# Row variances to inverse roots: bit guess on VectorE and Newton steps on GpSimd for tiles 3 to 9

## The edit

For the batches of tiles 3 to 5 and 6 to 9 there is no square root on ScalarE. VectorE adds the constant to the variance, halves it, and makes a first guess of the inverse root from its bits. GpSimd refines the guess by three Newton steps and makes the two derived values; each of its operations but the last two waits for the one before. ScalarE's normalisation of these tiles waits for GpSimd instead of VectorE. The batches of tile 0 and of tiles 1 to 2 are as before.

```diff
+ROOTED = 2
     for q, (a, b) in enumerate(BATCH):
-        at(8.3 + 1.7 * (b - 1) + 0.5, "sq", q)
-        at(8.3 + 1.7 * (b - 1) + 0.9, "rr", q)
+        if q < ROOTED:
+            at(8.3 + 1.7 * (b - 1) + 0.5, "sq", q)
+            at(8.3 + 1.7 * (b - 1) + 0.9, "rr", q)
+        else:
+            at(8.3 + 1.7 * (b - 1) + 0.5, "guess", q)
+            at(8.3 + 1.7 * (b - 1) + 0.6, "newton", q)
...
+                elif kind == "guess":
+                    q = slice(*BATCH[step[1]])
+                    half, shifted = MV[:, q, 1], RP1[:, q].bitcast(I32)
+                    dve.wait_ge(s_st, BATCH[step[1]][1])
+                    link(V.tensor_scalar(half, half, 1e-5, 0.5, ALU.add, ALU.mult))
+                    link(V.tensor_scalar(shifted, half.bitcast(I32), 1, None, ALU.arith_shift_right))
+                    V.tensor_scalar(RR[:, q].bitcast(I32), shifted, -1.0, float(0x5f3759df - 2 ** 22 - 2 ** 31), ALU.mult,
+                                    ALU.add).then_inc(s_guess, 1)
...
                 elif kind == "xn":
-                    act.wait_ge(s_rr, 1 + sum(i >= b for _, b in BATCH[:-1]))
+                    batch = sum(i >= b for _, b in BATCH[:-1])
+                    if batch < ROOTED:
+                        act.wait_ge(s_rr, batch + 1)
+                    else:
+                        act.wait_ge(s_rn, batch - ROOTED + 1)
...
+            turn = [0]
+
+            def settle(ins):
+                turn[0] += 1
+                ins.then_inc(s_newton, 1)
+                pool.wait_ge(s_newton, turn[0])
+
             for step in order:
                 kind = step[0]
-                if kind == "phi":
+                if kind == "newton":
+                    q = slice(*BATCH[step[1]])
+                    half, y, t = MV[:, q, 1], RR[:, q], NM[:, q]
+                    pool.wait_ge(s_guess, step[1] - ROOTED + 1)
+                    for _ in range(3):
+                        settle(G.tensor_tensor(t, y, y, ALU.mult))
+                        settle(G.tensor_tensor(t, t, half, ALU.mult))
+                        settle(G.tensor_scalar(t, t, -1.5, None, ALU.add))
+                        settle(G.tensor_tensor(y, y, t, ALU.mult))
+                    settle(G.tensor_tensor(t, MV[:, q, 0], y, ALU.mult))
+                    G.tensor_scalar(RP1[:, q], y, 1.0, None, ALU.add)
+                    G.tensor_scalar(NM[:, q], t, -1.0, None, ALU.mult).then_inc(s_rn, 1)
+                elif kind == "phi":
```

More of the change, by code:

```diff
@@ L468, in gnn_mix_moe @@
         s_hot, s_xz = sem("hot"), sem("xz")
+        s_guess, s_newton, s_rn = sem("guess"), sem("newton"), sem("rn")
         (s_link, s_w1h, s_w1s, s_w2s, s_nv, s_ns, s_nb, s_relu, s_h1h, s_h1s, s_xst, s_rstd, s_nm, s_sel, s_par, s_lgz, s_ohs, s_lq,
```

## What the kernel has to compute

```python
def _layernorm(x, axis=-1, eps=1e-05):
    m = jnp.mean(x, axis=axis, keepdims=True)
    v = jnp.var(x, axis=axis, keepdims=True)
    return (x - m) / jnp.sqrt(v + eps)

# x: (1250, 512) float32; src, dst: (20000,), dst ascending
xn = _layernorm(x, axis=-1)
x = x + gnn(xn, edges) + linear_attention(xn)     # q, k = elu(xn @ W + b) + 1
x = x + experts(_layernorm(x))
```

## The kernel as it stood

| what | value |
|---|---|
| median of three runs | 584.0 us (583.28 to 585.39) |
| span of the profiled execution | 581.2 us |
| TensorE matmul busy | 528.7 us (91%) |
| VectorE busy | 373.9 us (64%) |
| ScalarE busy | 247.9 us (43%) |
| GpSimd busy | 89.1 us (15%) |
| 20 to 26 us: TensorE / VectorE / ScalarE busy | 3.65 / 4.71 / 4.84 of 6 us |
| 26 to 32 us: TensorE / VectorE / ScalarE busy | 3.23 / 5.63 / 5.91 of 6 us |
| 32 to 40 us: TensorE / VectorE / ScalarE busy | 5.86 / 6.19 / 6.53 of 8 us |
| 40 to 50 us: TensorE / VectorE / ScalarE busy | 9.92 / 7.12 / 9.86 of 10 us |

### One profiled run, no edit

The page is one execution under the profiler, slowest core; times in us unless marked ns, Lnnn a source line. Parts: engine busy times, 40 slices in busy tenths (PEclk is TensorE's granted clock), DMA queues, the critical chain, the costliest instruction groups (busy, mean ns, idle before and its releaser), DMA issues.

```text
span 581.2 us, 8337 instructions
## 1 busy us (share of the span) xinstructions
PE 528.7 (91%) x2745; PEld 360.2 (62%) x2745; DVE 373.9 (64%) x1041; ACT 247.9 (43%) x498; POOL 89.1 (15%) x93
## 2 busy tenths in 40 slices
PE   1779999999999999999999999966898999999897
PEld 0335444455479888799999999853454444444345
DVE  4787787777876456448885322696655656564768
ACT  2889778677645434046664212351222122222110
POOL 4011111100000000000000000024143434354410
PEclk9989999999999999999999999987999999999999
DMA  8500000000020006091018212997899999999777
GB/s 305 185 1 2 1 1 1 1 1 0 2 73 0 1 1 218 0 358 69 1 60 339 73 56 70 425 350 231 304 394 417 417 417 417 413 419 413 284 267 290
DMA packets 31257, 105.70 MB, mean 182 GB/s; under 512 B 4912, under 2 KB 10033, under 8 KB 23404
## 3 DMA queue, kind: packets, MB, share of 16 engines
q1 hardware_dynamic: 21212, 86.09, 38.1%
q0 software_dynamic: 4880, 9.78, 4.6%
q10 hardware_dynamic: 5120, 9.26, 4.5%
HBM read 93.49 MB, written 17.84 MB: 192 GB/s over the span
## 4 chain that ended last, share of the span: by engine, by line
PE 63%; DMA 18%; DVE 10%; issue 6%; ACT 2%; DVEq 0%; POOL 0%; SPq 0%; POOLq 0%
DMA BIG<-xx_rows,TIDX 12%; PE PS L516 8%; PE PS L515 8%; PE PS L517 8%; PE PS L590 6%; PE PS L545 6%; PE PS L553 5%; DMA XG<-xx_rows,TIDX 5%; PE PS L619 4%; PE PS L620 4%; PE PS L732 3%; PE PS L579 3%; PE PS L805 2%; PE PS L790 2%; DVE BIG L1231 2%
## 5 line engine op out<-in xcount | busy, mean ns | idle before, releaser
L515 PE MATMUL PS<-ROUND 128*128 128x416 f32 (+3 forms) x232 | 83.8, 361 | 0.0
L516 PE MATMUL PS<-ROUND 128*128 128x416 f32 (+3 forms) x232 | 83.5, 360 | 0.0
L517 PE MATMUL PS<-ROUND 128*128 128x416 f32 (+3 forms) x232 | 83.4, 359 | 0.0
L805 PE MATMUL PS<-BIG 128*64 128x512 f32 x232 | 55.4, 597 | 8.4 <-DVE BIG L1213 7.3
L1038 DVE BATCH_NORM_STATS2 BST<-BIG 128x6 f32<-128x416 f32 (+1 forms) x36 | 20.7, 590 | 43.8 <-ACT BIG L1399 35.2
L939 DVE TENSOR_TENSOR BIG<-PS,BIG 128x280 f32 (+17 forms) x69 | 30.7, 445 | 24.7 <-PE PS L579 20.2
L619 PE MATMUL PS<-ROUND 128*128 128x416 f32 (+3 forms) x120 | 43.6, 363 | 2.3 <-DVE ROUND L955 1.8
L515 PEld LDWEIGHTS PS<-ROUND 128*128 128x128 f32 (+1 forms) x232 | 43.5, 188 | 2.6
L517 PEld LDWEIGHTS PS<-ROUND 128*128 128x128 f32 (+1 forms) x232 | 43.5, 188 | 2.5
L516 PEld LDWEIGHTS PS<-ROUND 128*128 128x128 f32 (+1 forms) x232 | 43.5, 188 | 2.4
L545 PE MATMUL PS<-BIG 128*128 128x512 f32 (+1 forms) x80 | 43.5, 657 | 0.7 <-ACT BIG L1291 0.7
(11 more groups left out here) (252 smaller groups left out, 954.5 us busy)
## 6 DMA issues: line engine op xcount, KB each, us to landing
BIG<-in_we SPq DMA_DIRECT2D x54, 1024.0 KB
XA<-in_we SPq DMA_DIRECT2D x6, 1024.0 KB
y_rows<-KVB SPq DMA_DIRECT2D x19, 256.0 KB
BIG<-y_rows SPq DMA_DIRECT2D x9, 512.0 KB, 7.2
BIG<-in_we SPq DMA_DIRECT2D x8, 512.0 KB
BIG<-in_wqkvp ACTq DMA_DIRECT2D x3, 1024.0 KB, 14.8
XA<-in_x SPq DMA_DIRECT2D x9, 256.0 KB, 9.0
xx_rows<-XA ACTq DMA_DIRECT2D x9, 256.0 KB, 3.6
```

Of the source, the lines that this page charges most:

```text
L515: mm(o, ah, bh, start=first, stop=False)
L516: mm(o, ah, bl, start=False, stop=False)
L517: return mm(o, al, bh, start=False, stop=last)
L805: ins = mm(PS[64 * j:64 * j + 64, b, :], HT[:, s, 128 * f2 + 64 * j:128 * f2 + 64 * j + 64], buf[:, 1024 + 512 * f2:1024 + 512 * f2 + 512] ...
```

## Measured

The changed kernel takes 582.09 us (median of 20 runs, 579.5 to 583.64), the kernel before 583.54 us (median of 20, 582.47 to 585.39). The two medians by themselves differ by 1.45 us, which lies in the same interval. The profiled execution took 579.97 us, its span 578.2 us: it is one of the quick ones, and shows 3.0 us where the timed runs hold about 2.

What follows compares the result with a forecast made beforehand. From 26 to 40 us TensorE waits for ScalarE's and VectorE's one-hot matrices, afterwards TensorE itself limits. Gains of 0.6 and 1.28 us (1.9) plus about half of a 1.5 us clock term made 2.6 us: 581.4 us, range 579.5 to 583.8.

Steps and rivals of the forecast that it cites:

- First load: ScalarE's table load at 27.30 us, ahead of TensorE's 1.39 us wait: removal gains 0.6 us, since VectorE's one-hot matrix limits it.
- Second load: ScalarE's table load at 36.53 us, ahead of TensorE's 2.22 us wait: bare in the chain, removal gains 1.28 us.
- Loads after 40 us: Two of the four vanishing ScalarE table loads: counted at nothing, since TensorE no longer waits for ScalarE there.
- The clock term: Four products after the 2.22 us wait: a shorter wait may avoid the clock's fall, up to 1.5 us, about half counted.
- GpSimd: Fifteen small operations at 0.7 us, 10.6 us together, end near 40 us before tile 3's normalisation at 43.54: off the path.
- The rival: Chained GpSimd steps over 1 us each, tile 3 normalised 3 to 4 us late: about 586 us; slower by over 0.3%, chance 0.08.

## Review

### Why the prediction was right, and which of its terms were not

**The cause.** The change is 0.34% (about 2.0 us of 583.5) faster because four loads of ScalarE's function table, 1.28 us each, leave a stretch in which TensorE waits for what ScalarE and VectorE make. With nothing but these loads taken away (the two root operations stand on ScalarE as before, as additions that need no other table), the kernel gains 0.29% (0.10 to 0.49%); with the loads put back into the changed kernel by a spare square root it gains nothing (ratio 1.0003, 0.9985 to 1.0020). The guess and the Newton steps by themselves bring or cost less than 0.2% in the timed runs. The Trainium skill ("ScalarE: Activation LUTs", section "What ACT_TABLE_LOAD costs") gives 1283 ns for a load and about 2.66 us for a switch together with a drain. The first agrees with the 1.28 us here; no row here shows a drain: the load at 22.91 us starts 0.03 us after the end of the operation ahead of it, and the next one starts 0.01 us after the load.

**The sum.** The forecast was 581.4 us, a gain of 2.6 us on the 584.0 us of three runs. It was made of 0.6 for the first load (at 27.3 us), 1.28 for the second (at 36.5 us) and 0.75 for half of a clock fall; the two loads from 40 us on were put at nothing. Measured were 582.09 us and about 2.0 us. The kernel before was profiled twice, and the kernel without the loads can be set beside the second of these profiles; both had no slow products from 20 to 50 us and equally long first products, but the one without the loads ran 0.13 us later from 23 us on, before any removed load was due. Counted from there, its lead was 0.47 us at the product behind the first load (30.70 against 31.04), 1.28 us at the product behind the second (39.04 against 40.19), and 1.8 us at the last two key products (99.93 against 101.59). Of the first load nothing had lasted by then, so the terms are 0, 1.28 and 0.5 for the later loads.

**First load: it did not last.** The forecast said that VectorE would take over as the limit and that 0.6 us would be kept. VectorE did take over: in the kernel without the loads TensorE's wait there names it (0.92 us), and the product came 0.47 us sooner. But VectorE's own row of work went on as before. Its sum of the keys for the second tile started at 35.31 against 35.18 us, and the exponential that waits for this sum at 36.03 against 35.90 us, which is the 0.13 us of the later start both times. ScalarE's wait ahead of it grew from 1.35 to 2.77 us, by about what the load had taken. The step that failed was to count a product that comes sooner as a gain, while the next link of the chain hung on VectorE.

**Second load: sized right.** "It lies bare in the chain, 1.28 us" held: it stood behind the wait for VectorE, between the exponential's two operations, and the product at 40.19 us came 1.28 us sooner without it, counted the same way.

**Loads after 40 us: wrongly taken for free.** The profile of before showed no wait of TensorE there, and the step concluded that ScalarE had room. But in that execution TensorE's clock was down (four products in 3.44 us instead of 1.92), and the slowness hid the wait. Profiled again, the kernel before kept its clock and waited 1.06 us for a normalisation behind the load at 40.1 us. In the kernel without the loads the lead shrank to 0.8 us at 41.45 us, where VectorE was the limit, and grew to 1.8 us at the transposes (42.84 against 44.50 us), where that wait was gone. With only the loads of tiles 3 to 5 removed, 0.61 us of such a wait were left, and the ratio was 0.9980 instead of 0.9966; with only those of tiles 6 to 9 removed the wait was gone and the last key product came 1.0 us sooner, at a ratio of 0.9990. The intervals of these ratios overlap, so this term rests on the traces.

**The clock term: not a steady one.** The fall behind the 2.22 us wait was not caused by it alone: in three other executions the same wait of 2.2 us was followed by products at 1.92 us. Nor was it worth 1.5 us where it came: the kernel before reached its last key product at 102.3 us with the fall and at 102.0 us without. In the changed kernel the fall stood at 27 us in both profiles, behind waits of 2.30 and 2.14 us. In the first profile of either kernel the granted clock is 1.00 in the stretches on either side, and falls to the lower of its two levels, 1.2 instead of 2.4 GHz, for part of the one between (mean 0.83 from 40 to 50 us before, 0.72 from 26 to 32 us after). That the sum came near is in part luck: 0.6 and 0.75 us were counted and did not come, and the 0.5 us that were counted at nothing did.

**GpSimd: right, with room to spare.** It was priced at 0.7 us an operation and 10.6 us a batch; it took about 0.3 us a step and 4.3 us. The rival, that steps of over 1 us each make tile 3 late, was off by a factor of three to four. VectorE's guess was not quite free: TensorE's wait behind it was 0.82 us, and 0.28 us with the guess moved later. Set beside the second profile of the kernel before, and counted from the product at 22 to 24 us, the changed kernel won 1.45 us up to the last key product in both of its profiles, and the kernel without the loads 1.8 us; the timed runs don't tell these two apart. With tiles 1 and 2 done the same way, tile 1 was normalised 1.1 us late, and an early table load brought nothing. That the work went to GpSimd matters all the same. On VectorE the same steps made the kernel 588.49 us (ratio 1.0072), since 2.0 us a batch stood in the chain of the nearly full engine.

**What the profiled pair overstates.** Its 3.0 us include 1.1 us that are there before any removed load is due: the first six key products took 4.44 us in one and 5.49 us in the other. A kernel with the same change, but the guess of tiles 6 to 9 later, and 5.00 us for these products ended that stage 2.2 us ahead of the second profile of before. Whether the change has a hand in how often the quick start occurs stays open. The timed runs of the changed kernel spread over 4.1 us, those of before over 2.9 us.

**What was left.** VectorE was the next limit: with the statistics of tiles 6 to 9 moved behind the stretch the kernel took 579.66 us (ratio 0.9934), and with the last table load in idle time and the edge checks later 578.57 us (0.9917, 0.9885 to 0.9949), faster than both kernels. The step between these two lies inside their intervals.

### What to carry to other kernels

Count the switches between function tables in the stretch where the limiting engine is short of work, and expect a load back in full only where the engine that it stands on arrives last all the way to the next link of the chain: ask which other engine is a few tenths of a microsecond behind the one that is relieved, and move what isn't needed soon (here statistics of tiles that are normalised past 60 us) out of its way. Small dependent operations that aren't due soon are well placed on an idle GpSimd, and badly on an engine in the chain. A missing wait proves slack only if the waiting engine ran at full clock: profile the kernel before twice before a term of the sum is built on one slow stretch.

### What the runs showed of the hardware

VectorE and GpSimd hold each other up in some operations that run together. VectorE's first operation of the guess for four tiles took 0.53 us in the changed kernel, while GpSimd's addition ran; with the statistics and this guess moved later, GpSimd being idle then, the same operation took 0.17 us. VectorE's timeline of the changed kernel, and GpSimd's:

```profile
38.48 0.53 DVE L899 TENSOR_SCALAR MV<-MV 128x4 f32<-128x4 f32 x1
39.04 0.17 DVE L900 TENSOR_SCALAR RP<-MV 128x4 int32<-128x4 int32 x1
```

```profile
37.71 1.27 POOL L1503 TENSOR_TENSOR KSUM<-KSUM,BIG 128x512 f32<-128x512 f32 x1 [4.48 <-DVE BIG L918]
```

GpSimd's operation ended at 38.98 us and VectorE's at 39.01 us, as if it had waited. In the kernel with the later statistics VectorE's operation stood alone, and a small multiplication on GpSimd, 0.20 us elsewhere, was the one held up, behind an operation of VectorE with two inputs (VectorE's timeline, then GpSimd's):

```profile
50.58 0.17 DVE L900 TENSOR_SCALAR MV<-MV 128x4 f32<-128x4 f32 x1
...
52.06 0.68 DVE L919 TENSOR_TENSOR BIG<-BIG 128x512 f32<-128x512 f32 x1
```

```profile
52.13 0.68 POOL L1492 TENSOR_TENSOR RR<-RR,NM 128x4 f32<-128x4 f32 x1
```

The Trainium skill ("SBUF — State Buffer", section "Summary: rules for kernel authors") says that when VectorE is in a 2-port mode, or has two inputs in SBUF while GpSimd reads there, the second to issue blocks until the first is done. The second pair of rows agrees with the case of two inputs; the first pair agrees too, but no row names VectorE's mode. Other operations ran beside GpSimd's addition at their usual length, as the statistics of the last tile at 37.54 us (0.69 us).

Outside the changed stage, a fall of TensorE's granted clock between 157 and 215 us adds 1.6 us in some executions: the time from the last query product to the last of the four products ahead of the first linear layer was 57.2 us in both profiles of both kernels, but 58.8 us in five others, among them the one with the loads left out and the one with the loads put back, these two at a granted clock of 0.83 from 170 to 180 us. The experts' stage varied by up to 2.7 us between profiles (181.6 to 184.3 us from the last product of the second linear layer to the last of the experts'), with no relation to the edits. One profile of each kernel could not have told a gain of 2 us.
